# Two post-norm transformer layers on eight cores: one meeting of the engines between stages in place of two

**Trace summary.** How to read it: one execution, slowest core, us unless ns; L and a number is a source line. 1 busy time by engine, 2 the same in 40 slices (tenths; PEclk the granted TensorE clock), 3 DMA queues, 4 the chain that set the end, 5 groups by cost and what they waited for, 6 DMA issues and landing times. The chain is left out here.

```text
span 415.9 us, 7676 instructions; the slowest of 8 cores (411.8 to 415.9 us)
## 1 busy us (share of the span) xinstructions
PE 369.1 (89%) x2627; PEld 244.4 (59%) x2627; DVE 263.4 (63%) x728; ACT 223.9 (54%) x447; POOL 116.4 (28%) x179
## 2 busy tenths in 40 slices
PE   4789999999999996877899995978899999996991
PEld 2445565666656653543676762865376776564891
DVE  7479999989686600648988501642769885524533
ACT  1232385779688872542577772546266734306543
POOL 6002551811204341105550001404002756301000
PEclk9986999999999997799999998898999999999997
DMA  5060230000000000014026000890744000000000
GB/s 135 0 152 2 51 72 6 9 2 7 4 12 6 5 10 6 2 26 108 10 53 161 4 4 1 284 292 5 185 119 101 2 2 2 0 2 2 1 2 13
DMA packets 25718, 19.33 MB, mean 46 GB/s; under 512 B 11600, under 2 KB 23088, under 8 KB 25552
## 3 DMA queue, kind: packets, MB, share of 16 engines
q1 hardware_dynamic: 25248, 18.45, 17.6%
q0 software_dynamic: 432, 0.39, 0.4%
HBM read 11.09 MB, written 1.18 MB: 30 GB/s over the span
## 5 line engine op out<-in xcount | busy, mean ns | idle before, releaser
L546 ACT ACTIVATE attn_pr<-psum 128x512 f32<-128x512 f32 (+1 forms) x216 | 109.7, 594 | 38.9 <-PE psum L682 38.3
L670 PE MATMUL psum<-kpad,qp 128*128 128x512 f32 (+3 forms) x256 | 82.9, 392 | 4.0 <-ACT qp L532 2.2
L605 DVE TENSOR_REDUCE attn_mx<-psum 128x1 f32<-128x512 f32 x128 | 78.9, 683 | 6.5 <-PE psum L670 6.3
L682 PE MATMUL psum<-qp,kpad 128*128 128x256 f32 (+3 forms) x320 | 78.8, 337 | 0.0
L682 PEld LDWEIGHTS psum<-qp,kpad 128*128 128x128 f32 x320 | 52.8, 190 | 22.6 <-ACT attn_pr L546 13.0
L601 DVE CUSTOM_DVE_ANT_0 psum<-psum,maskq_sb 128x128 f32<-128x128 f32 (+3 forms) x128 | 58.4, 529 | 11.1 <-PE psum L670 10.7
L670 PEld LDWEIGHTS psum<-kpad,qp 128*128 128x128 f32 x256 | 45.9, 194 | 20.6 <-issue 6.0
L695 PE MATMUL psum<-attn_pr,v 128*32 128x256 f32 (+3 forms) x640 | 54.9, 450 | 0.0
L502 POOL TENSOR_SCALAR kpad<-kc,rows_sb,onerow_sb 128x512 fp32r<-128x512 f32 x48 | 36.1, 768 | 48.6 <-PE psum L650 39.9
L130 PE MATMUL psum<-maskq_sb 128*128 128x512 bf16 (+1 forms) x127 | 38.5, 442 | 5.8 <-PEq L67 3.9
L509 POOL TENSOR_SCALAR_AFFINE_SELECT attn_pr<-attn_pr 128x512 f32<-128x512 f32 x32 | 20.2, 635 | 69.0 <-ACT attn_pr L546 69.0
(11 more groups left out here) (188 smaller groups left out, 538.5 us busy)
## 6 DMA issues: line engine op xcount, KB each, us to landing
ex_w<-in_w SPq DMA_DIRECT2D x44, 128.0 KB, 3.5
kc<-khi SPq DMA_DIRECT2D x12, 128.0 KB, 2.3
attn_qa<-attn_qa SPq DMA_DIRECT2D x4, 256.0 KB, 3.3
attn_kb<-attn_ka SPq DMA_DIRECT2D x2, 512.0 KB, 4.8
attn_values<-attn_vs SPq DMA_DIRECT2D x2, 512.0 KB
ex_w<-attn_values SPq DMA_DIRECT2D x2, 512.0 KB, 4.2
kc<-klo SPq DMA_DIRECT2D x6, 128.0 KB, 2.3
qp<-qhi SPq DMA_DIRECT2D x6, 128.0 KB, 2.4
```

Of the source, the lines that this page charges most:

```text
L546: act.activation(pr[chunk_no[n, c] % RING][:, j:j + heads, a:a + w], tiles[at % TILES][:, 0:heads * w].rearrange("p (j q) -> p j q", q=w), ...
L605: last_read = dve.reduce_max(dst, w[:, 0:heads * keys].rearrange("p (j k) -> p j k", j=heads), AX.X, negate=True)
L670: last = pe.matmul(w[:, keys * h:keys * h + keys], qp[:, job.g, q:q + P], kpad[:, job.g, j + h, BANK * x:BANK * x + keys], start=True, sto ...
L682: last = pe.matmul(tiles[at % TILES][:, job.at(c, h)], kpad[:, job.g, j + h, P * c:P * c + P], qp[:, job.g, job.q0 + a:job.q0 + job.qw], s ...
```

**Timings so far.**

| | before |
|---|---|
| time, three runs | 418.94, 419.93, 431.11 us (median 419.93) |
| the profiled execution's own time | 417.6 us |
| span of the slowest core (core 3) | 415.9 us (8 cores: 411.8 to 415.9) |
| granted TensorE clock, core 3 | 0.957 of full speed |
| TensorE busy | 369.1 us (89%) |
| VectorE busy | 263.4 us (63%) |
| ScalarE busy | 223.9 us (54%) |
| GpSimd busy | 116.4 us (28%) |

**Computes.**

```python
x = _layernorm(x + _L0_attn_ref(x, ...))   # causal attention, 16 heads of 8
x = _layernorm(x + _L0_ffn_ref(x, ...))    # non-causal attention, router, top 2 of 8 experts, 0.3 * moe
x = _layernorm(x + _L1_attn_ref(x, ...))   # 16 heads of 64, causal over rows of 256
x = _layernorm(x + _L1_ffn_ref(x, ...))    # router, top 2 of 14 experts, clip(x + moe)
```

**Change tried.** The second meeting is left out between stages. A stage's semaphores are not freed at its end but handed to the next stage, which has taken its own numbers by then; GpSimd clears the old ones at the start of the next stage, ahead of its own work there, and they become free for the stage after. Only the last stage is followed by a clear and a second meeting.

```diff
 class Phase:
 
 
+    done = []
+
     def __init__(self, nc, tag):
         self.nc, self.tag, self.buffers, self.semaphores = nc, tag, ExitStack(), []
 
@@ -60,11 +62,20 @@
 
     @contextmanager
     def block(self):
+        if Phase.done:
+
+            self.nc.clear_and_free_semaphores(Phase.done)
         with self.buffers:
             with self.nc.Block() as block:
                 yield block
-            self.nc.clear_and_free_semaphores(self.semaphores)
-            self.nc.all_engine_barrier()
+        Phase.done = self.semaphores
+
+    @staticmethod
+    def end(nc):
+
+        nc.clear_and_free_semaphores(Phase.done)
+        nc.all_engine_barrier()
+        Phase.done = []
@@ -1505,6 +1516,7 @@
         norm_phase(nc, K, "norm3", K.xo, K.xto, "clip", out=t["out"])
+        Phase.end(nc)
```

**Predicted.** The prediction took the meeting itself, with all engines idle, to bound the kernel at stage boundaries: 6.0 us saved, less 0.6 for clears and 0.5 for jumps, net 4.9 off about 419.4, giving 414.5 us, range 411.8 to 418.0.

**Outcome.** The kernel now needs 1.4% less time.

The changed kernel takes 413.55 us (median of 6 runs, 412.76 to 417.11) against 420.67 us for the kernel before in the same comparison. The ratio is 0.9857, with a 95% interval of 0.9808 to 0.9905: 6.0 us less of 420, and between 4.0 and 8.1.

The account below looks back on a forecast made before the run.

Parts of the forecast that it names:

- The two meetings stand 0.5 to 0.6 us apart, at 11 boundaries, all on the path: 11 x 0.55 = 6.0 us.: At 11 stage boundaries, clear and second meeting together hold every engine 0.5 to 0.6 us; dropping the meeting saves 6.0 us.
- Where GpSimd opens the stage its drain and clear still lie on the path, 3 x 0.2 = 0.6 us.: At norm1, norm2 and norm3, opened by GpSimd's sum, its drain and clear still cost 0.2 us each, 0.6 us back.
- The jump to the next stage's code may show, 11 x 0.05 us.: Between stages, the code jump perhaps hidden behind the second meeting could show by some 0.05 us each, 0.5 us, an estimate.
- the way to a slower kernel: At boundaries, code fetch hid behind the second meeting; GpSimd's clear adds 11 x 0.2 us: 422 us; over 2% slower, chance 0.03.
- No other work moves.: Across the kernel, no other work moves; transfers and table loads only start half a microsecond earlier.
- the forecast of 4.9 us: Over the whole kernel, the net gain after clears and jumps: 4.9 us off about 419.4 us.

**Why the prediction was right, and where its terms were off.**

The main cause of the gain is that the second meeting of all engines, and the wait for the clear ahead of it, went from 11 boundaries: together they had held every engine for 0.54 us on the mean, 5.9 us in all. The meeting is the larger part, 0.33 us each, 3.7 us. With it alone put back, the clears left where the change puts them, the kernel took 418.8 us, 1.000 of the time before, against 413.6 us without it; of these 5.3 us a part is TensorE's clock, which fell in attn0 on six cores of eight with the longer halt. From the 5.9 us go 1.6 us of clears that still hold up three stages.

- **"The two meetings stand 0.5 to 0.6 us apart, at 11 boundaries, all on the path: 11 x 0.55 = 6.0 us."** Right. By the trace's nanoseconds the releases were 0.40 to 0.66 us apart, 5.9 us together. Two stages in which the clock played no part show it: project1 became 0.56 us shorter and attn2, by the median over the cores, 0.50.
- **"Where GpSimd opens the stage its drain and clear still lie on the path, 3 x 0.2 = 0.6 us."** Right mechanism, size off: it is 1.6 us. The prediction took one clear for a stage, as in the kernel before. On alternating numbers the semaphores lie in pieces, and the three stages start with 2, 4 and 2 clears, each with a drain of its own. Without them norm1, norm2 and norm3 became 0.4, 0.8 and 0.4 us shorter, and the kernel took 412.1 us. At norm2 the four clears cost more than the 0.60 us halt they replaced: it took 6.45 us against 6.27.
- **"The jump to the next stage's code may show, 11 x 0.05 us."** It does not. At each of the 11 boundaries TensorE's first weight load, or ScalarE's table load where TensorE starts later, came 0.08 to 0.10 us behind the release (core 3), with one meeting as with two. So these 0.5 us of the sum were nothing. With them falls the way to a slower kernel, in which the code's fetch hid behind the second meeting and which was put at 422 us. The Trainium skill (Advanced Engine Details and Errata, Control Flow Timing) gives an unconditional branch about 51 ns; that would fit within these 0.08 us, and the starts here neither confirm nor contradict it.
- **"No other work moves."** This is the step that failed. TensorE's clock moved. After a halt of 1.37 us ahead of route0 the clock was at its lower level (1.2 GHz) for most of the next 3 us, granted 0.50 to 0.56, on seven cores of eight, and after 0.72 us at the upper one (2.4 GHz) on seven; with the old boundary put back there alone, route0 went from 3.3 to 5.5 us on a mean core. With it put back ahead of attn0 alone, where the halt is 2.2 us in place of 1.6, attn0 went from 142.4 to 145.1 us.

The clock also took time back. In norm0 the changed kernel (core 0) got its full clock earlier and lost it again (stretch, us, then busy us and instructions of TensorE, its weight loads, VectorE, ScalarE, GpSimd, then the granted clock, DMA share, GB/s):

```profile
161.40:165.00 3.60, 3.46 (x16) 3.48 (x18) 1.27 (x4) 1.49 (x2) 2.48 (x2) 0.53 0.02 5
165.00:171.00 6.00, 3.73 (x19) 1.64 (x17) 4.30 (x23) 3.68 (x10) 0.00 (x0) 1.00 0.00 0
171.00:175.00 4.00, 3.93 (x13) 1.81 (x13) 0.97 (x2) 1.22 (x3) 0.00 (x0) 0.58 0.00 0
```

The kernel before (core 0) was at 0.50 from 162.6 to 168 us and at 0.93 from there to 176. In the changed kernel TensorE ran dry for 2.1 us, from 169.0 to 171.1 us, and the transposes and fill matmuls behind that ran at the lower clock. norm0 took 13.3 us before on seven cores, and after 12.6 to 12.7 us on three and 13.9 to 14.3 us on five. moe1, 28.0 us on all cores before, took 27.5 to 27.7 us on six and 29.4 us on two.

The balance, with the stages' means over both profiles of the changed kernel: the kernel reached its last meeting at 408.25 us against 413.3, 5.05 us earlier. The halts and clears account for 5.9 - 1.6 = 4.3 us. What each stage moved beyond its own halt and clears is -1.0 us in attn0, -1.2 in route0 and -0.4 in norm1, and +0.95 in norm0, +0.4 in attn1 and +0.6 in moe1, and -0.75 us over all 12. In route0, attn0, norm0 and norm1 the granted clock shows it case by case. With so few profiles the sum of these is a rough one.

So the forecast of 4.9 us agrees with the 4.8 us of the mean core in the timed runs, and in part by luck. Three sizes were off and cancelled: the clears cost 1.0 us more than counted, the 0.5 us for the jumps was nothing, and the clock, counted as nothing, gave some 0.5 to 0.8 us net. That the gains and losses of the clock, 2 us and more each way, came out so near to one another follows from nothing in the prediction. The slowest core shows 6.0 us, with an interval that holds both, and 413.55 us against 414.5.

The Trainium skill (TensorE: Matmul & The Clock Gate, What's actually happening) warns that the same kernel starts with more or fewer slow matmuls from run to run, and calls the cost of that under 1% of a typical span. No run here isolates the start. In the middle of the kernel the traces show the like from core to core: one program put attn0 at 142.7 us on four cores and 145.3 on four. This single dip cost 2.6 us of 415, 0.6%, but there are several in one execution.

**What to carry to other kernels.**

A meeting of all engines cost 0.33 us here, and whatever stood between it and the one before it, 0.54 us together; where resources can alternate between stages, the meeting that protects their reuse can go. Look then at what its work was moved in front of: a clear that every engine used to wait for is free only where the engine that carries it isn't the first the stage waits for, and alternating numbers can turn one clear into four.

Where TensorE's halts change by tenths of a microsecond, read its granted clock stage by stage on all cores before crediting a stage's time to the edit. Clock effects were larger than the edit's own in single stages, went both ways, and mostly cancelled over the kernel.

**What the runs showed of the hardware that was not expected.**

- A halt 0.3 to 0.8 us longer moved TensorE's clock between its two levels. Ahead of route0 the clock stayed up on all eight cores after 1.05 us, was down on all eight after 1.51 us and on seven after 1.37 us. It is no clean bound: after 0.72 us it was down on 6 cores of 40. Ahead of attn0 it was down for part of 19 to 26 us on 4, 6 and 7 of 8 cores after 2.17, 1.94 and 2.17 us, and on none of 40 after 1.60 us.
- In attn0 the fall came late. In the kernel before (core 3) the matmuls at 19.92 us, right after the halt, and behind it took 0.47 and then 0.39 us each, and the first slower one, 0.48 us, came at 21.13 us, 1.2 us after the halt's end. In the changed kernel (core 3) the same matmul took 0.40 us.
- Every piece of a cleared range of semaphores brought a drain of GpSimd's queue of its own: 19 clears of 46 to 239 ns came with 19 drains of 53 to 110 ns.
